# Decoder layer on 8 cores: one mask product a step, groups 2 to 7 projected in halves, and a new order of work on every engine

### Which function is being tuned?

```python
x = layernorm(x + attention(x))          # 16 heads of 128, 8 K/V heads, RMS norm of q and k
x = layernorm(x + mamba(ctx, gate=x))    # conv, silu, softplus, scan over 16 states, y * silu(x)
x = layernorm(x + ffn(x))                # ternary weights, relu^2 quantized to 255 levels
# attention
mask = (col >= L - 128) & (col <= row)   # masked to -inf: one triangle of the last 128 keys
probs = softmax(where(mask, -inf, (q @ k.T) * scale))
out = (probs @ v) @ Wo.T
# ffn
w1 = ternary(c_fc); h = relu(x @ w1) ** 2
xmax = max(h, axis=-1); h = round(h / xmax * 255) / 255 * xmax
out = h @ ternary(c_proj).T
```

### Which lines change?

- The mask is added once a step, by one product of 128 x 256 columns into the masked block of both heads of one token tile. Its place is read from a small input (`masked_tile`) into a register; before, four products of 128 columns with flagged identities did this. The last step has two such products.
- Groups 0 and 1 are plain f32, groups 2 to 7 are split, all by GpSimd.
- The residual x of the output projection comes from f32 transposes of xT into PA; x is no longer loaded.
- FFN: the second layer norm's output is only centred before it is transposed, and its rstd goes into the scales behind; its parts and w1 are f32r in place of f16. The rounded activations carry an added constant so that their lower half-words are f16 numbers; these are transposed in place, and the constant comes off when PSUM is read. The copies to bf16 before the transposes are gone.
- q and k are transposed under two semaphores, the counts of idle fill products are smaller, and all engines list their work in a new order.

```diff
-FILL = (48, 24, 16, 14, 14, 8, 40)
-WHOLE = 1
-SPLIT = range(WHOLE, 5)
+FILL = (30, 20, 10, 10, 6, 6, 24)
+WHOLE = 2
+SPLIT = range(WHOLE, KV_HEADS)
...
             def scores(s):
...
                 for t in range(LT):
                     for j in range(REP):
                         nc.tensor.matmul(PC[:, t, j * L:(j + 1) * L], qT[:, j * L + t * P:j * L + (t + 1) * P],
-                                         kT[:, :], start=True, stop=False)
-                        last = nc.tensor.matmul(PC[:, t, j * L + t * P:j * L + (t + 1) * P], flag_ident[:, t],
-                                                mask16[:, :], start=False, stop=True)
+                                         kT[:, :], start=(j == 0), stop=False, skip_group_check=True)
                     if s + 1 == STEPS:
-                        last.then_inc(last_scores, 1)
+                        nc.tensor.matmul(logits[:, t, :, t], flag_ident[:, t], mask16[:, :, :], start=False,
+                                         stop=True, skip_group_check=True).then_inc(last_scores, 1)
                 if s + 1 < STEPS:
-                    last.then_inc(scores_done, 1)
+                    nc.tensor.matmul(logits[:, bass.ds(masked, 1), :, bass.ds(masked, 1)], ident16[:, :],
+                                     mask16[:, :, :], start=False, stop=True, skip_group_check=True)\
+                        .then_inc(scores_done, 1)
...
+            def residual(t):
+                pe.wait_ge(qkv_ready[t], STEPS)
+                for c in range(HC):
+                    nc.tensor.matmul(PA[:, t, c * P:(c + 1) * P], xT_sb[:, c, t * P:(t + 1) * P], ident[:, :],
+                                     is_transpose=True, start=(c == 0), stop=False, skip_group_check=True)
...
# GpSimd, after
+            high_weights(2)
+            low_weights(2)
+            last_identity()
+            high_weights(3)
+            low_weights(3)
+            high_weights(4)
+            low_weights(4)
+            normalize(0, 0)
+            normalize(0, 1)
+            high_weights(5)
+            normalize(1, 0)
+            normalize(1, 1)
+            low_weights(5)
+            high_weights(6)
...
+            low_weights(7)
+            normalize(4, 0)
+            normalize(4, 1)
+            add_y(2)
...
# ScalarE, from the last decays on, after
+            decay(6, 0)
+            decay(6, 2)
+            take_pT(6)
+            normalize_last(1)
+            scale_weights(0)
+            decay(7, 0)
+            take_late_attn()
+            take_pT(7, 1)
+            take_pT(7, 0)
+            decay(7, 2)
+            round_weights(0)
+            take_last_attn(0)
+            sum_magnitudes(1, 0)
+            take_last_attn(1)
+            sum_magnitudes(1, 1)
+            rstd_of(0, LT)
...
+            gate_sigmoid()
+            scale_weights(1)
+            rstd_of(1, 1)
+            scale_x2()
+            first_parts()
+            round_weights(1)
...
# VectorE, the end, before
-            moments(1, 0, x2p)
-            clip_weights(0)
-            dve.wait_ge(rstd_ready[1], 1)
-            apply(1, 0, x2p, x2, slice(0, HID)).then_inc(xn_ready[1], 1)
...
-            for h in range(2):
-                dve.wait_ge(rounded[h], 1)
-                nc.vector.tensor_scalar(act_q[:, halves[h]], act_sq[:, halves[h]], -ROUND, None, ALU.add)\
-                    .then_inc(act_q_ready, 1)
# and after
+            scan(6)
+            output_of(6)
+            input_of(dve, 7)
+            scan(7)
+            sum_states(dve, 0)
+            output_of(7)
+            state_output(0)
+            moments(0, 0)
+            moments(0, 1)
+            magnitude_of(1)
+            clip_weights(0)
+            state_output(1)
...
+            times_gate()
+            moments(1, 0)
+            centre_x2()
+            second_parts()
...
# PE, the end of attention, after
+            scores(7)
+            attend(5)
+            out_project(4)
+            out_project(5)
+            out_project(6)
+            out_project(7)
+            transpose_probs(6)
+            out_project(8)
+            out_project(9)
+            attend(6)
+            transpose_probs(7)
+            out_project(10)
+            out_project(11)
+            out_project(12)
+            attend(7)
+            out_project(13)
+            out_project(14)
+            out_project(15)
+            total_magnitude(1)
```

More of the change, by code:

```diff
@@ L467, in _ @@
[L467 to L472, removed]
+                for j in range(REP):
+                    last = nc.gpsimd.tensor_scalar(probs[:, s % 2, t, j], probs[:, s % 2, t, j],
+                                                   rsinv[:, s % 2, t * REP + j:t * REP + j + 1], 1.0,
+                                                   ALU.mult, ALU.mult)
@@ L474, in _ @@
+            normalize(5, 0)
+            normalize(5, 1)
             add_y(3)
             input_of(pool, LATE)
-            for k in range(4, CHUNKS):
-                add_y(k)
+            add_y(4)
+            add_y(5)
+            add_y(6)
+            add_y(7)
             sum_states(pool, 1)
@@ new lines, in _ @@
+            squares(0, 0)
+            silu_sigmoid(0)
+            silu_log1p(1)
+            squares(0, 1)
+            log_norms(0)
+            inverse_norms(0)
+            take_qkv(1)
+            scale_k(0)
+            exp_A()
+            squares(1, 0)
+            take_qT(0)
+            silu_sigmoid(1)
+            squares(1, 1)
+            log_norms(1)
+            inverse_norms(1)
+            take_qkv(2)
+            scale_k(1)
+            squares(2, 0)
+            exponentials(0, 0)
@@ new lines, in _ @@
+            exponentials(0, 1)
+            softplus_parts(0)
+            softplus_parts(1)
+            squares(2, 1)
+            log_norms(2)
+            inverse_norms(2)
+            softplus_exp()
+            softplus_log1p()
+            take_pT(0)
+            exponentials(1, 0)
+            exponentials(1, 1)
+            take_qT(2)
+            decay(0, 0)
+            take_qkv(3)
+            squares(3, 0)
+            squares(3, 1)
+            log_norms(3)
+            inverse_norms(3)
@@ new lines, in _ @@
+            take_pT(1)
+            exponentials(2, 0)
+            decay(0, 2)
+            take_qT(3)
+            exponentials(2, 1)
+            take_qkv(4)
+            squares(4, 0)
+            decay(1, 0)
+            squares(4, 1)
+            decay(1, 2)
+            log_norms(4)
+            inverse_norms(4)
+            decay(2, 2)
+            decay(2, 0)
+            take_pT(2)
+            exponentials(3, 0)
+            exponentials(3, 1)
+            take_qT(4)
+            take_qkv(5)
@@ new lines, in _ @@
+            squares(5, 0)
+            squares(5, 1)
+            log_norms(5)
+            inverse_norms(5)
+            take_qT(5)
+            take_pT(3)
+            exponentials(4, 0)
+            exponentials(4, 1)
+            decay(3, 0)
+            decay(3, 2)
+            sum_magnitudes(0, 0)
+            sum_magnitudes(0, 1)
+            take_qkv(6)
+            squares(6, 0)
+            squares(6, 1)
+            log_norms(6)
+            inverse_norms(6)
+            take_pT(4)
+            decay(4, 0)
@@ new lines, in _ @@
+            exponentials(5, 0)
+            take_qT(6)
+            exponentials(5, 1)
+            decay(4, 2)
+            take_qkv(7)
+            squares(7, 0)
+            squares(7, 1)
+            log_norms(7)
+            inverse_norms(7)
+            take_qT(7)
+            exponentials(6, 0)
+            exponentials(6, 1)
+            take_last_kT()
+            take_pT(5)
+            decay(5, 2)
+            decay(5, 0)
+            normalize(6, 0)
+            exponentials(7, 0)
+            exponentials(7, 1)
@@ new lines, in apply_x3 @@
+            def apply_x3():
+                apply(2, 0, x3, slice(0, HID))
+            norm_weights()
+            add_tap(0, 0)
+            add_tap(1, 0)
+            add_tap(0, 1)
+            add_tap(0, 2)
+            add_tap(0, 3)
+            add_tap(1, 1)
+            add_tap(1, 2)
+            add_tap(1, 3)
+            low_xT()
+            silu_exponent(0)
+            take_qkv(0)
+            silu_exponent(1)
+            take_kT(0)
+            take_qkv(1)
+            silu(0)
+            silu(1)
@@ new lines, in _ @@
+            row_max(0)
+            negate_A()
+            negate_max(0)
+            take_xdbl()
+            take_first_qT()
+            take_kT(1)
+            invert_sums(0)
+            take_qkv(2)
+            row_max(1)
+            take_k(2)
+            softplus_kept()
+            negate_max(1)
+            softplus_lost()
+            softplus_log()
+            softplus_rest()
+            take_pT(0)
+            take_kT(2)
+            softplus_sum(0)
+            softplus_sum(1)
@@ new lines, in _ @@
+            dt_times_u(0)
+            invert_sums(1)
+            dt_times_u(1)
+            take_attn(0)
```

(174 more changed lines are left out.)

800 lines of the change are left out of this document (345 added, 455 removed).

### What does the profiler show before the change?

One profiled execution on the slowest core, in us unless ns is written; L12 is line 12 of the kernel. 1 busy time (PEld: TensorE's weight loads), 2 busy tenths in 40 slices (PEclk: granted clock), 3 DMA queues, 4 the chain that ended last, 5 costly groups with the idle time before them and its releaser, 6 DMA issues. The chain is left out here.

```text
span 125.0 us, 2075 instructions; the slowest of 8 cores (121.8 to 125.0 us)
## 1 busy us (share of the span) xinstructions
PE 111.1 (89%) x682; PEld 79.7 (64%) x682; DVE 90.9 (73%) x164; ACT 94.7 (76%) x296; POOL 39.6 (32%) x53
## 2 busy tenths in 40 slices
PE   6956999899599999699999998989999999999940
PEld 6843467477467767346647546857878989874820
DVE  0046353854998989998996798297689989976841
ACT  4023578999997998897999989999799479971611
POOL 4200859009715041007019008205410852500000
PEclk9997799999999999999999999999999999999997
DMA  4798058502898899504004004000000000000001
GB/s 105 139 293 302 24 173 329 166 16 18 180 351 161 235 344 406 241 3 166 4 0 168 0 5 160 8 0 0 0 8 0 0 3 0 0 8 0 0 0 42
DMA packets 3835, 12.69 MB, mean 101 GB/s; under 512 B 456, under 2 KB 880, under 8 KB 3696
## 3 DMA queue, kind: packets, MB, share of 16 engines
q1 hardware_dynamic: 3824, 12.55, 33.3%
HBM read 12.40 MB, written 0.16 MB: 100 GB/s over the span
## 5 line engine op out<-in xcount | busy, mean ns | idle before, releaser
L454 POOL TENSOR_SCALAR probs<-probs,rsinv 128x256 f32<-128x256 f32 x24 | 13.0, 560 | 37.8 <-DVE rsinv L948 37.8
L852 DVE TENSOR_TENSOR_SCAN st<-dA,dBu 128x1024 f32<-128x1024 f32 x8 | 19.1, 2392 | 0.6 <-ACT dA L576 0.4
L1116 PE MATMUL PA<-w_sb,xT_sb 128*128 128x512 f32 x32 | 16.7, 653 | 2.4 <-DMA w_sb<-in_w_qkvT 2.4
L561 ACT ACTIVATE probs<-PC,nbias,rinv 128x256 f32<-128x256 f32 x32 | 17.6, 563 | 1.3 <-DVE nbias L823 0.7
L1156 PE MATMUL PC<-kT,qT 128*128 128x256 f32 x64 | 17.9, 402 | 0.1
L1107 PE MATMUL PD<-warm 128*128 128x128 bf16 x238 | 15.9, 230 | 1.2 <-DVE warm L753 1.0
L1107 PEld LDWEIGHTS PD<-warm 128*128 128x128 bf16 x238 | 15.0, 104 | 2.1 <-DVE warm L753 1.0
L495 ACT ACTIVATE square<-qkv 128x128 bf16<-128x128 f32 x48 | 14.3, 303 | 2.4 <-DVE qkv L762 2.2
L1215 PE MATMUL PA<-wo_sb,attnT 128*128 128x256 f32 x64 | 15.1, 381 | 0.0
L576 ACT ACTIVATE dA<-dt,A 128x255 f32<-128x255 f32 x32 | 13.7, 506 | 0.8 <-DVE st L852 0.8
L1215 PEld LDWEIGHTS PA<-wo_sb,attnT 128*128 128x128 f32 x64 | 11.9, 190 | 2.5 <-issue 1.0
(11 more groups left out here) (158 smaller groups left out, 206.5 us busy)
## 6 DMA issues: line engine op xcount, KB each, us to landing
w_sb<-in_w_qkvT SPq DMA_DIRECT2D x8, 512.0 KB, 6.7
b_all<-b_scratch SPq DMA_DIRECT2D x4, 512.0 KB, 8.5
wo_sb<-in_w_oT SPq DMA_DIRECT2D x1, 2048.0 KB, 18.2
c_all<-c_scratch SPq DMA_DIRECT2D x4, 256.0 KB, 9.3
w_sb<-in_c_fc SPq DMA_DIRECT2D x2, 512.0 KB, 11.2
w_sb<-in_c_projT SPq DMA_DIRECT2D x2, 512.0 KB, 3.5
xT_sb<-in_xT SPq DMA_DIRECT2D x1, 256.0 KB, 5.6
x_sb<-in_x SPq DMA_DIRECT2D x1, 256.0 KB, 18.1
```

The source lines that it names most:

```text
L454: last = nc.gpsimd.tensor_scalar(probs[:, s % 2, t, j], probs[:, s % 2, t, j], rsinv[:, s % 2, t * REP + j:t * REP + j + 1], 1.0, ALU.mult ...
L561: last = nc.scalar.activation(probs[:, s % 2, t, j], PC[:, t, j * L:(j + 1) * L], ACT.Exp, bias=nbias[:, s % 2, k:k + 1], scale=rinv[:, s ...
L852: nc.vector.tensor_tensor_scan(st[:, :, :].rearrange("p n l -> p (n l)"), dA[:, k % 2].rearrange("p n l -> p (n l)"), dBu[:, k % 2].rearra ...
L1116: last = nc.tensor.matmul(PA[:, t, :], xT_sb[:, c, tokens], w_sb[:, s % RING, c], start=(c == 0), stop=(c == HC - 1))
```

### How long did it take before?

| what | value |
|---|---|
| time, three runs | 124.74, 125.3, 139.24 us (median 125.3) |
| profiled execution: span of the slowest core | 125.0 us (cores 121.8 to 125.0) |
| busy, whole span | PE 111.1, VectorE 90.9, ScalarE 94.7, GpSimd 39.6 us |
| 24 to 40 us | PE 14.62, VectorE 12.29, ScalarE 14.92, GpSimd 7.58 of 16 us |
| 55 to 70 us | PE 14.78, VectorE 12.63, ScalarE 13.81, GpSimd 5.90 of 15 us |
| 70 to 85 us | PE 14.12, VectorE 12.18, ScalarE 14.08, GpSimd 3.56 of 15 us |
| 85 to 97 us | PE 12.00, VectorE 9.58, ScalarE 10.70, GpSimd 3.62 of 12 us |
| 97 to 107 us | PE 10.00 (72 products of it only keep the engine busy), VectorE 9.41, ScalarE 7.49 of 10 us |
| GpSimd, high part of a group (L440) | 3 times, mean 1326 ns |
| chain of waits | PE from 81.84 to 98.69, scan and its output to 105.35, then one engine after another to 122.85 |

### Faster or slower?

Run time went down by 6.4%.

The kernel after took 117.45 us (median of 5 runs, 116.04 to 117.6), the kernel before 126.29 us (5 runs); the ratio is 0.936, with a 95% interval of 0.927 to 0.944. Some executions of any kernel on this chip are slow (before: 136.99 and 139.24 us); the medians count them, the ratios leave them out. In the profiled executions the median core span fell from 122.3 to 113.3 us, about 9.0 us.

What follows compares the result with a forecast made beforehand. It took PE to bound the kernel from about 24 to 97 us; 3.7 (PE's products) + 1.0 (behind attention) + 0.5 (orders) - 0.2 (w1's format) = 5.0 us, and 125.3 - 5.0 = 120.3 us, range 117.0 to 123.8.

Steps and rivals of the forecast that it cites:

- Less work on PE comes off the end: Attention, 24 to 97 us: PE bounds, so its 3.7 us of cheaper products shorten the kernel if VectorE can be reordered.
- Two groups more in split form: Weight products on PE: three groups become split (2.76 us each), one plain (3.45), saving net 1.4 us.
- The masks: Score products on PE: one mask of double width for four a step saves about 0.27 us a step, 2 us in all.
- The residual: Output projection on PE: making the residual by transposes saves some 0.3 us.
- 0.5 us for the new orders: Attention and its end: 0.5 us for the half decay moved ahead and the other new orders.
- half of the last decay: End of attention: it runs ahead of the last probabilities, so the last scan should not end later than PE.
- The way to the other side: Attention: GpSimd's parts for three more groups delay normalizations and slow VectorE, about 128 us; slower by over 2%: 0.06.
- The clip and the copy that leave the chain: Behind attention: VectorE's clip of w1 (0.58 us) and the copy to bf16 (0.44) leave the chain, saving 1.0 us.
- the wider format of w1: FFN: w1's wider format gives 0.2 us back.

### Why was the prediction right, and where its reasons were not?

The forecast was 120.3 us with a range of 117.0 to 123.8; measured were 117.45 us. Direction and range held, at the range's fast end, but the sum got there from the wrong terms. Work taken from PE was priced too high and the new orders far too low, and these two errors have opposite signs. That the time lies in the range is in part luck.

**The main cause is the new order of work, on PE and on VectorE together.** With four mask products and groups 5 to 7 as plain f32 products put back into the kernel after, about 3.6 us more work on PE, it still took 117.7 us, ratio 0.941 to the kernel before, for 0.936. With all the new work of PE in the old order, it took 129.2 us, ratio 1.033. And with only PE's or only VectorE's instructions of the first six steps put back into the old order, the kernel after took 125.8 and 126.5 us (ratios 1.011 and 1.013), with both 127.6 us. So each of the two orders is needed. Whether ScalarE's and GpSimd's new orders are needed too is not shown: neither was undone alone.

**"Less work on PE comes off the end."** This step failed. The forecast took PE as the bound because it was busy for nine tenths of the attention stage, and counted 3.7 us of cheaper products one for one. (It read PE as idle for 0.2 to 1.4 us in each stretch from 24 to 97 us; from 85 to 97 us its own table has no idle time.) The products did get cheaper, by 3.3 us for split products, masks and residual, and by about 3.7 us with the transposes and the rest. But with the masks and the residual alone changed in the kernel before, 2.3 us of products bought 0.6 us (124.4 us, ratio 0.995): PE's waits, the time from the first projection to the end of the output projection that no product accounts for, rose from 6.2 to 8.6 us on core 4. What PE no longer did it spent waiting, for results that go round over the other engines (the scaling of k, the normalized probabilities, the copies). In the new order about 3.6 us bought 1.7 us of median core span (115.0 to 113.3), and the times hardly tell the two apart.

**The sizes of the product terms.** Two groups more in split form were put at 1.4 us and brought 1.0: the first product of each half of a split group holds PE for about 0.3 us and not for 0.23, so that a half of six products takes 1.47 us and a group 2.94, not 2.76, against 3.45 in plain form. The masks were put at 2 us and brought 1.8. The residual was put at 0.3 us, for which no row stood, and brought 0.5 (0.9 to 0.4 us).

**"0.5 us for the new orders."** This is the term that was sized wrong by most. The new order with the old masks and the old plain groups, but with the new residual, end and FFN that come with it, is worth 0.059 of the time, about 7.3 us. About 0.5 us of that is the residual and 0.8 us the FFN. PE's waits fell from 6.2 to 0.9 us in it, and the first layer norm stopped waiting for the last scan, which is another 1.3 us (5.4 to 4.1 us from the end of the output projection to the gate's product). As the timelines read, PE has other products in its list while a result is on its way, and VectorE's scaling of k mostly runs clear of GpSimd's parts of the weights (mean 305 ns a tile, 375 before, with twice as many parts). How the gain divides among the many moves is open. Transposing q ahead of the wait for k, alone in the kernel before, did not move the time (ratio 0.999), though on six of eight cores PE then idled about 1 us less. Nor did the place of half of the last decay, put back in the kernel after (116.2 us, ratio 0.933).

**The way to the other side, "about 128 us".** It named the right mechanism: GpSimd's parts for more groups hold up VectorE, and PE waits. It happens in full when the order does not make room: with all the new work of PE and its parts on GpSimd in the old order the kernel took 129.2 us, and PE waited 8.2 us in all for VectorE's scaling of k, 2.6 us before. The scalings themselves took 3.9 us longer (7.9 us in all, 4.0 before); the rest is that they began later. That scaling takes 0.47 us for two tiles, and took 1.2 to 2.8 us where a low part (GpSimd's subtraction of a group's rounded weights, about 2.4 us) ran across it. By the Trainium skill, page "SBUF — State Buffer", section "SBUF: two separate sides", VectorE in a 2-port mode or with two inputs in SBUF and GpSimd share one pair of ports, which is locked for a whole instruction while the other engine fully blocks; the trace agrees, since a pair of scalings ended 0.28 us after the part that held it, twice (40.27 after 39.99 us, 51.35 after 51.07 us). The forecast gave a slower kernel a chance of 6 in 100. The change escaped it by its order; with GpSimd's order alone moved from there to that of the kernel after, the kernel was no faster (131.4 us, ratio 1.045).

**The FFN.** The clip and the copy that leave the chain, less the wider format of w1, were put at 0.8 us; from the gate's product to the end core 4 took 15.5 us before and 14.6 after, 0.8 us less. Of it 0.6 us lies ahead of the first product up, where the clip of w1 stood (4.39 to 3.77 us from the gate's product), and 0.2 us between there and the first product down (5.60 to 5.36 us), where the copy went and the wider format came in. This step was right, by the timelines; no run undid it alone.

### What carries over to other kernels?

A busy share of nine tenths did not make TensorE the bound here. Count the engine's waits between products, and see whether they lie in a ring that runs over other engines. If so, work taken off that engine can turn into waits, and the order of the engines in the ring can be what pays. Orders must be changed together, since a new list on one engine with an old one on another can lose all that both would gain. Before work is handed to GpSimd, look at which short VectorE operations between SBUF tensors it can run across, and whether another engine waits for one of them.

### What did the runs show of the hardware?

VectorE and GpSimd held one another up in both directions. GpSimd's four normalizations of 128 x 256 took 1.85 us in the kernel after (at 68.24 us on core 4), and 4.25 us when a scan of VectorE (2.65 us) and its product with c ran beside them, in the run with VectorE's old order. A scaling of 128 x 128 took 0.28 us alone, and 2.4 us at most.

A wait can cost twice. With all of PE's new work and GpSimd's new order in the old order of the other engines, PE stood for 3.7 us from 46.6 us on, its granted clock around the end of the wait fell to half, the lower of the two levels (1.2 GHz), for about 3 us, and split products started 0.42 us apart, not 0.23. Windows of that run, PE of core 0 (window, length, busy and count, granted clock, DMA share, GB/s):

```profile
49.00:50.00 1.00, 0.00 (x0) 1.00 0.89 360
50.00:51.00 1.00, 0.70 (x4) 0.64 0.83 340
51.00:52.00 1.00, 1.00 (x7) 0.50 0.74 303
52.00:53.00 1.00, 1.00 (x5) 0.50 0.41 160
53.00:54.00 1.00, 1.00 (x5) 0.65 0.22 78
54.00:55.00 1.00, 1.00 (x9) 1.00 0.97 299
```

On core 0 the clock fell as PE began again at 50.30 us. That is no rule: on core 7 of the same execution it fell while PE still stood (its window, then PE's first product behind the wait):

```profile
48.90:49.40 0.50, 0.00 (x0) 0.76 0.00 0
...
49.45 1.97 PE L1180 MATMUL PD<-ident,probs 128*128 128x128 f32 x8 [3.64 <-POOL probs L455]
```

Nor does each wait bring a dip: with VectorE's old order PE of core 4 stood for 2.1 and 2.2 us, and its granted clock was 1.00 from 24 to 100 us. In the kernel after no wait among the steps is over 0.9 us by the page, and its granted clock shows no such dip.
